# A graph block: edge preparation behind the first keys, rows weighed in pairs, three edge steps per query phase

### What does this kernel compute?

```python
# graph attention: softmax over the incoming edges of each node
e = leaky_relu(a_src[src] + a_dst[dst], 0.2)
e = exp(e - segment_max(e, dst)[dst])
msg = xh[src] * (e / segment_sum(e, dst)[dst])[:, :, None]
out = segment_sum(msg, dst) + bias            # then a batch norm
# linear attention, 4 layers
h = layernorm(x, ln1)
q = softmax(heads(h @ Wq) * scale, axis=-1)   # over the 32 features of a head
k = softmax(heads(h @ Wk) * scale, axis=-2)   # over the nodes
x = x + (q @ (k.T @ heads(h @ Wv))) @ Wo + bo
x = x + gelu(layernorm(x, ln2) @ W1 + b1) @ W2 + b2
# then x + gnn + mix, and on top of it the experts (top 1, with a capacity)
```

### What does the change do?

The block of VectorE's code that prepares the edges becomes a function, called in the first layer after the keys' maxima. A step's rows are weighed by eight operations on two rows each, in place of two on eight rows each, every one followed by the sums of its two rows. The queries of layers 1 to 3 have three edge steps in place of four; layer 0 has four in its queries in place of two and, by the sum, 15 in its feed in place of 14. The number of steps stays 100.

```diff
-        SHARES = {"keys": 4, "values": 5, "queries": 4, "feed": 15}
-        FIRST = {"queries": 2, "feed": NSTEP - (L - 1) * sum(SHARES.values()) - 2}
-        HEAVY = 7
+        SHARES = {"keys": 4, "values": 5, "queries": 3, "feed": 15}
+        FIRST = {"queries": 4, "feed": NSTEP - (L - 1) * sum(SHARES.values()) - 4}
+        HEAVY = STEP // 2
...
-            edge.step(dve.memset(same_h[:, :, 0:1], 0.0))
...
-            dve.wait_ge(rows_gathered, 16 * NT)
-            for t in range(NT):
-                edge.link(dve.tensor_scalar(junk2, got_rows[:, t, :], keep["node"][:, t:t + 1], 0.0, ALU.is_lt, ALU.add, accum_out=count2[:, t:t + 1]))
...
-            edge.link(dve.tensor_copy(ad_h[:, :, 0], ad0[:]))
+            def edge_start():
+                edge.step(dve.memset(same_h[:, :, 0:1], 0.0))
...
+                dve.wait_ge(rows_gathered, 16 * NT)
+                for t in range(NT):
+                    edge.link(dve.tensor_scalar(junk2, got_rows[:, t, :], keep["node"][:, t:t + 1], 0.0, ALU.is_lt, ALU.add, accum_out=count2[:, t:t + 1]))
...
+                edge.link(dve.tensor_copy(ad_h[:, :, 0], ad0[:]))
...
-            def edge_weigh(s, half):
+            def edge_weigh(s, c):
                 b = s % RING
-                if half == 0:
+                if c == 0:
                     dve.wait_ge(p_ready, seen(s + 1))
-                part = got[:, b, half * HALF:(half + 1) * HALF]
+                part = got[:, b, c:c + 2]
                 edge.link(dve.tensor_tensor(part[:, :, 0:D].rearrange("p c (h e) -> p c h e", e=DH), part[:, :, 0:D].rearrange("p c (h e) -> p c h e", e=DH),
-                                            part[:, :, D:D + HEADS, None].broadcast_to([P, HALF, HEADS, DH]), ALU.mult))
+                                            part[:, :, D:D + HEADS, None].broadcast_to([P, 2, HEADS, DH]), ALU.mult))
...
             def edge_part(s, part):
+                edge_weigh(s, 2 * part)
                 if part == 0:
-                    edge_weigh(s, 0)
-                elif part == 1:
                     edge_carry(s)
-                    edge_sums(s, 0, 2)
-                elif part == 2:
-                    edge_sums(s, 2, HALF - 2)
-                elif part == 3:
-                    edge_weigh(s, 1)
-                elif part == 4:
-                    edge_sums(s, HALF, 3)
-                elif part == 5:
-                    edge_sums(s, HALF + 3, 3)
-                else:
-                    edge_sums(s, HALF + 6, HALF - 6)
+                edge_sums(s, 2 * part, 2)
...
                 dve.tensor_scalar(kbias[:], kmax[:], -SCALE, None, ALU.mult).then_inc(kbias_ready, 1)
+                if l == 0:
+                    edge_start()
```

More of the change, by code:

```diff
@@ L579, in mix @@
         NSTEP = E_LOCAL // STEP
-        HALF = STEP // 2
         RING = 3
@@ L738, in _ @@
             edge = Chain(dve, edge_done)
-            edge.step(dve.memset(same_h[:, :, 0:1], 0.0))
-            edge.step(dve.memset(apart[:, W1:W1 + 1], FAR))
-            edge.step(dve.memset(logit[:, :, 0:1], FAR))
-            dve.memset(r0[:, NT:NT + 1], float(E)).then_inc(r0_ready, 1)
-            dve.wait_ge(rows_gathered, 16 * NT)
-            for t in range(NT):
-                edge.link(dve.tensor_scalar(junk2, got_rows[:, t, :], keep["node"][:, t:t + 1], 0.0, ALU.is_lt, ALU.add, accum_out=count2[:, t:t + 1]))
@@ L747, in _ @@
[L747 to L758, removed]
-            edge.link(dve.tensor_copy(ad_h[:, :, 0], ad0[:]))
+            def edge_start():
+                edge.step(dve.memset(same_h[:, :, 0:1], 0.0))
+                edge.step(dve.memset(apart[:, W1:W1 + 1], FAR))
+                edge.step(dve.memset(logit[:, :, 0:1], FAR))
+                dve.memset(r0[:, NT:NT + 1], float(E)).then_inc(r0_ready, 1)
+                dve.wait_ge(rows_gathered, 16 * NT)
+                for t in range(NT):
+                    edge.link(dve.tensor_scalar(junk2, got_rows[:, t, :], keep["node"][:, t:t + 1], 0.0, ALU.is_lt, ALU.add, accum_out=count2[:, t:t + 1]))
+                edge.after()
+                dve.scalar_tensor_tensor(out=r0[:, 0:NT], in0=keep["chunk_f"][:], scalar=float(CH), in1=count2[:], op0=ALU.mult, op1=ALU.add).then_inc(r0_ready, 1)
+                edge.link(dve.memset(carried[:], 0.0))
+                dve.wait_ge(r0_ready, seen(2))
+                dve.wait_ge(shifted, 32)
+                edge.step(dve.tensor_scalar(scat_f[:], r1[:], -1.0, 0.0, ALU.add, ALU.max))
+                edge.link(dve.tensor_tensor(keep["empty"][:], r0[:, 0:NT], r1[:], ALU.is_equal))
+                edge.link(dve.tensor_copy(keep["last"][:], scat_f[:]))
+                edge.link(dve.scalar_tensor_tensor(out=scat_f[:], in0=keep["empty"][:], scalar=BIG, in1=r0[:, 0:NT], op0=ALU.mult, op1=ALU.add))
+                dve.tensor_copy(scat_i[:], scat_f[:]).then_inc(scat_ready, 1)
+                edge.link(dve.tensor_scalar(keep["empty"][:], keep["empty"][:], FAR, None, ALU.mult))
+                dve.wait_ge(ad0_loaded, 16)
+                edge.link(dve.tensor_copy(ad_h[:, :, 0], ad0[:]))
```

### What did one profiled run look like?

One profiled execution on the slowest core, in us unless ns is written; L12 is line 12 of the kernel. 1 busy time (PEld: TensorE's weight loads), 2 busy tenths in 40 slices (PEclk: granted clock), 3 DMA queues, 4 the chain that ended last, 5 costly groups with the idle time before them and its releaser, 6 DMA issues. The chain is left out here.

```text
span 4644.2 us, 52944 instructions
## 1 busy us (share of the span) xinstructions
PE 3193.7 (69%) x16064; PEld 2763.9 (60%) x16064; DVE 2997.3 (65%) x5854; ACT 1548.6 (33%) x3478; POOL 2589.8 (56%) x1881
## 2 busy tenths in 40 slices
PE   5148789966678996576799856669992034368890
PEld 4137678855556885465588745548882023268890
DVE  8231887766688776668867767787774446145557
ACT  3045244534314443441344344214440001122221
POOL 1456158877846888785588887747881600400006
PEclk8569999987889997788899978889996565579995
DMA  7325345567745656775455667645556540122214
GB/s 195 88 56 150 84 139 158 158 177 199 221 141 141 165 155 169 198 206 171 134 156 160 166 187 218 191 111 164 157 155 184 113 134 0 36 87 75 76 56 115
DMA packets 435395, 655.45 MB, mean 141 GB/s; under 512 B 217459, under 2 KB 362687, under 8 KB 421853
## 3 DMA queue, kind: packets, MB, share of 16 engines
q0 software_dynamic: 229152, 234.57, 20.6%
q10 hardware_dynamic: 67032, 251.55, 17.7%
q1 hardware_dynamic: 139065, 167.82, 13.1%
HBM read 354.06 MB, written 299.66 MB: 141 GB/s over the span
## 5 line engine op out<-in xcount | busy, mean ns | idle before, releaser
L721 POOL DMA_INDIRECT mix_got<-node_rows_dram,tok_ie x1600 | 2220.7, 1388 | 915.2 <-issue 478.6
L804 DVE SCALAR_TENSOR_TENSOR mix_got<-mix_got,mix_same_in 125x264 f32<-125x264 f32 x1500 | 739.2, 493 | 48.3
L1075 PE MATMUL mix_ps<-mix_hT,mix_w 128*128 128x250 f32 x3200 | 716.7, 383 | 12.5 <-ACT mix_uT L1223 12.5
L1065 PE MATMUL mix_ps<-mix_w,mix_uT 128*125 128x256 f32 x3200 | 706.2, 379 | 0.0
L1075 PEld LDWEIGHTS mix_ps<-mix_hT,mix_w 128*128 128x128 f32 x3200 | 616.5, 195 | 86.0 <-ACT mix_uT L1223 14.4
L1065 PEld LDWEIGHTS mix_ps<-mix_w,mix_uT 128*125 128x125 f32 x3200 | 600.4, 188 | 89.1
L788 DVE TENSOR_TENSOR mix_got<-mix_got 125x2048 f32<-125x2048 f32 x200 | 457.1, 2286 | 42.0 <-ACT mix_got L1100 39.5
L960 PE MATMUL mix_ps<-keep_ident,mix_xhat 125*128 125x125 f32 x800 | 138.5, 302 | 349.5 <-ACT mix_xhat L1130 349.5
L1223 ACT ACTIVATE mix_uT<-mix_ps,mix_b 128x250 f32<-128x250 f32 x800 | 316.9, 475 | 183.1 <-PE mix_ps L1075 182.3
L1846 POOL DMA_INDIRECT coll_got<-ybuf_dram,held_slot x50 | 70.0, 1400 | 483.6 <-PEq L1823 468.7
L960 PEld LDWEIGHTS mix_ps<-keep_ident,mix_xhat 125*128 125x128 f32 x800 | 110.8, 158 | 381.8 <-ACT mix_xhat L1130 231.7
(11 more groups left out here) (340 smaller groups left out, 5830.7 us busy)
## 6 DMA issues: line engine op xcount, KB each, us to landing
edge_out_dram<-mix_got ACTq DMA_DIRECT2D x100, 1904.0 KB
mix_hL<-hT_dram SPq DMA_DIRECT2D x200, 250.0 KB, 3.6
mix_got<-node_rows_dram,tok_ie POOLq DMA_INDIRECT x1600, 4.3
hT_dram<-mix_hT SPq DMA_DIRECT2D x100, 250.0 KB
edge_out_dram<-mix_got ACTq DMA_DIRECT2D x100, 221.0 KB
exp_w<-in_L_ffn_w_dram ACTq DMA_DIRECT2D x16, 1024.0 KB
mix_w<-in_L_mix_W_dram ACTq DMA_DIRECT2D x8, 1024.0 KB, 9.2
exp_tok<-buf_dram SPq DMA_DIRECT2D x32, 246.0 KB
```

The source lines that it names most:

```text
L721: pool.indirect_dma_start(got[:, b, c, 0:D + HEADS], None, dram["node_rows"], bass.IndirectOffsetOnAxis(ap=ie[:, e:e + 1], axis=0)).then_i ...
L804: edge.link(dve.scalar_tensor_tensor(out=got[:, b, c, 0:D + HEADS], in0=past, scalar=same_in[:, s % 2, c:c + 1], in1=got[:, b, c, 0:D + HE ...
L1065: last = pe.matmul(tok(ps[6 + g.b])[:, t, :], uT[:, g.b, f, t * P:(t + 1) * P], w2[:, f, :], start=(f == 0), stop=(f == FC - 1))
L1075: last = pe.matmul(feat(ps[2 + f // 2])[:, f % 2, :], w1[:, kc, f * 128:(f + 1) * 128], hT[:, g.b, kc, :], start=(kc == 0), stop=(kc == KC ...
```

### How fast was the old version?

| | |
|---|---|
| median of 3 runs | 4646.05 us (4644.32 to 4651.13) |
| the profiled execution | 4646.1 us, span 4644.2 us |
| PE busy | 3193.7 us (69%) |
| DVE (VectorE) busy | 2997.3 us (65%) |
| ACT (ScalarE) busy | 1548.6 us (33%) |
| POOL (GpSimd) busy | 2589.8 us (56%) |
| granted TensorE clock, mean | 0.831 |

### Did it help?

New time over old: 0.974, so faster.

The changed kernel takes 4529.89 us (median of 4 runs, 4520.63 to 4531.68) against 4648.59 us of the kernel before (median of 4): ratio 0.974, 95% interval 0.9722 to 0.9758. It is 119 us faster; the forecast was 49 us, and the range ended at 4568 us.

What follows compares the result with a forecast made beforehand. The prediction took edge preparation to hold up the layer stack, VectorE to bound the queries and PE to fill the feeds. Its terms -45 - 40 + 27 + 5 + 10 - 6 = -49 us gave 4597 us, range 4568 to 4630.

Steps and rivals of the forecast that it cites:

- the weighing was priced by VectorE's time alone: Edge steps: two operations of 2.28 us become eight near 0.68 us, 5.4 against 4.6 us, 0.8 us more a step.
- the term forecast at +4 us: Weighing in pairs: 10 us lost in the 13 query steps, perhaps 6 us back from finer pieces.
- The other terms: Earlier first queries -45 us, query steps of layers 1 to 3 -40, layer 0's queries +27, first feed +5.
- the two steps added to the first queries: Layer 0's queries: two more edge steps at 13.5 us each, 27 us lost.
- The prediction's window of the last feed: Profile window with 15 edge steps, taken as the model for the first feed, where PE is busy 361 of 385 us.
- The way named for a slower result: All 100 steps delayed by 0.8 us, 80 us, finer pieces giving nothing back: about 4673 us; chance of slower 0.05.
- The preparation behind the first keys: First layer: keys and values finish some 110 us earlier, first queries start near 397 instead of 442 us, 45 us won.
- the whole 110 us: First layer: keys and values finish some 110 us earlier, but only 45 us of it are won at the first queries.
- ScalarE's wait for the scatter: Ahead of the first queries ScalarE waits for scatters and first row gathers, ending at 392.6 us, so queries start near 397.
- A step less in the queries: Queries of layers 1 to 3, bound by VectorE: one edge step less each at 13.5 us, 40 us won.
- The step added to the first feed: Layer 0's feed: one more edge step where PE is busy 361 of 385 us, estimated cost 5 us.
- The VectorE time that the short multiplications add to the queries: Only the 13 steps in queries pay 0.8 us in full: 10 us, perhaps 6 us back by an earlier softmax chain.

### Why was the prediction wrong?

The direction was right, the size was not: 49 us were forecast, 119 us measured (4529.89 us, ratio 0.974).

**The main cause, and the step that failed: the weighing was priced by VectorE's time alone.** The prediction took eight short multiplications for two long ones as a cost of 0.8 us a step, 4 us in the sum (10 us in the queries, 6 us given back), and the feeds as filled by TensorE, busy 361 of 385 us. What the length of the multiplication does to GpSimd was left out. A row gather that begins on GpSimd while VectorE multiplies ends about 1.07 us after that multiplication, so it lasted up to 3.28 us beside one of 2.28 us, up to 1.69 us beside one of 0.69 us, and 1.20 us undisturbed. The mean of the 1600 gathers fell from 1.388 to 1.290 us, and a step's 16 gathers with their pauses, in the second layer's feed, from 27.5 to 25.6 us. The feeds of layers 1 to 3 had each waited 77 to 79 us for those rows, in 13 of 15 steps; they then waited 10 to 20 us and became 20 us shorter, from 400 to 380 us from shift to shift in layers 1 and 2. With the long multiplications put back into the changed kernel it took 4596.88 us, 67 us more, and these feeds were about 21 us longer again. So the term forecast at +4 us was -67 us. With four short multiplications directly one after another in the kernel before, at the place of each long one, the feeds of layers 1 and 2 fell to 378 us and the kernel from 4648.44 to 4599.0 us; with one multiplication of 4.4 us over all 16 rows these feeds rose to 414 and 415 us and the kernel to 4721.68 us, though VectorE had less to do.

**The other terms came out by luck.** They summed to -53 us (45 and 40 us won, 27 and 5 us lost), and the change with the long multiplications gained 51.6 us (4648.44 to 4596.88 us). But each was too small, and the misses cancelled: in that run the first queries' first logits came 56 us earlier, the queries of layers 1 to 3 were 47 us shorter, and the two steps added to the first queries cost 32 us and the one added to the first feed 21 us.

The trace before had the main cause in view: VectorE waited 78.8 us for gathered rows in the second layer's feed, and gathers took between 1.2 and 3.3 us. The prediction's window of the last feed, cut at 387 us, ended before its last step; from shift to shift the feeds took 400 us.

**The way named for a slower result** was that 0.8 us more per step would delay all 100 steps, because edge work also paces keys, values and feed. Edge work did pace the feeds of layers 1 to 3, but through the gathers, and the sign was the other way: a step's gathers took 1.9 us less in the second layer's feed.

**The preparation behind the first keys**, forecast at 45 us: moved alone, it brought the kernel from 4649.19 to 4590.54 us, 59 us less (interval of the ratio 0.985 to 0.9889). That it would not win the whole 110 us was right: the first logits come at 396 to 397 us, when the first step's rows are in. The term was too small because in the kernel before the first logits came at 452.85 us, after a wait for the edge inputs, and not at the values' end at 442 us. Also, ScalarE's wait for the scatter was named as the last one; it was VectorE's wait for the first step's rows.

**A step less in the queries**, forecast at 13.5 us each before the cost of the short multiplications: with the long ones the query phases of layers 1 to 3 were 15.7 us shorter in the mean (190.4 to 174.7 us), close to the 16 us of VectorE's time that a step takes there (168.2 less 152.3 us). The slope of 13.5 us came from the first layer's window, which held 11 us before its first logits. In the changed kernel these three phases gave 50 us. Likewise the two steps added to the first layer's queries cost 37 us from the first logits on, not 27; with the long multiplications they cost 32 us.

**The step added to the first feed**, forecast at 5 us, cost 1.1 us, but only because of the short multiplications: with the long ones the first feed with 15 steps took 399.7 us against 378.2 us with 14.

**The VectorE time that the short multiplications add to the queries**, forecast at 10 us less 6 us, depended on the steps there. With four steps, the queries of layers 1 to 3 became 3 to 10 us longer by short multiplications between the sums and 6 to 7 us by short ones in a row; with three steps they did not (173.7 us in the mean with short ones, 174.7 with long). The granted TensorE clock, a mean over stretches at the higher and at the lower of its two levels, was 0.82 to 0.88 in the queries with four steps and 0.89 to 0.91 with three, whichever the multiplication; the same 504 matmuls took 121 to 129 us and 113 to 117 us. Whether the clock followed the waits or made them was not tried, and stays open.

### What carries over to other kernels?

Where GpSimd issues indirect DMAs that something waits for, price a long VectorE operation by what it does to those issues too: compare the duration of one issue beside it and away from it in the timeline. Splitting such an operation can pay although it makes VectorE busier. And take a phase's length between the rows that open and close it, and check which wait repeats at every step, before calling the busiest engine its bound.

### What did the runs show of the hardware?

Not every operation of VectorE held a gather back. In the trace before, the two additions into the residual have the same shape (125x512, 0.69 us): one reads PSUM and SBUF, and all 67 gathers that began inside it took 1.20 to 1.22 us; the other reads two operands from SBUF, and the 7 gathers that began in its first 0.3 us took 1.56 to 1.58 us, ending 1.07 to 1.08 us after it. The reductions over one operand (0.68 to 0.69 us, in PSUM or SBUF) held none that began in their first 0.3 us: 1.20 to 1.22 us. The weighing reads two operands from SBUF. But two operands are not the only case: of the 34 gathers that began inside a copy of 0.27 us, which reads one operand from SBUF (125x128), 26 took 1.31 to 1.33 us and ended 1.08 to 1.09 us after it. A gather that came first was not held: the 4 that began in the first 0.03 us of a 0.69 us weighing of the changed kernel took 1.20 to 1.21 us. What sets the 1.07 us behind the operation was not tried.

The Trainium skill (SBUF — State Buffer, Who interferes with whom, and Summary: rules for kernel authors) states this rule: "A DVE instruction with two SBUF inputs contends with a GpSimd instruction that reads SBUF", and the one that issues second stands until the first is done. The traces agree: a gather held by a 2.28 us, a 0.69 us or a 4.42 us weighing ended 1.07 to 1.08 us after it. The gathers read their row numbers from SBUF; that it is this read that waits was not tried by itself.
